# Later steps for the placement pieces, and VectorE casts at steps 10 to 15, in a vision attention kernel

**Profiler page.** How to read it: one execution, slowest core, us unless ns; L and a number is a source line. 1 busy time by engine, 2 the same in 40 slices (tenths; PEclk the granted TensorE clock), 3 DMA queues, 4 the chain that set the end, 5 groups by cost and what they waited for, 6 DMA issues and landing times.

```text
span 4183.2 us, 76041 instructions
## 1 busy us (share of the span) xinstructions
PE 3804.5 (91%) x26064; PEld 2272.1 (54%) x26064; DVE 3465.9 (83%) x5742; ACT 2886.8 (69%) x5922; POOL 1327.9 (32%) x1068
## 2 busy tenths in 40 slices
PE   7998989899898998989899898999989899898974
PEld 2655646465464655646465564645646465564653
DVE  7879879788897979889798897979889798897972
ACT  5857768586775858667586776858677586776842
POOL 1123405142241523405142241523305142241426
PEclk9999999999999999999999999999999999999976
DMA  5000203021030300203021020301203021020001
GB/s 99 12 19 21 53 9 68 18 56 29 10 60 16 62 23 26 51 9 61 15 49 27 8 54 14 55 20 23 44 6 55 14 44 26 5 51 14 19 22 31
DMA packets 174775, 136.04 MB, mean 33 GB/s; under 512 B 78463, under 2 KB 153675, under 8 KB 174408
## 3 DMA queue, kind: packets, MB, share of 16 engines
q0 software_dynamic: 43728, 76.65, 10.3%
q1 hardware_dynamic: 129990, 53.55, 5.2%
q10 hardware_dynamic: 690, 0.98, 0.1%
HBM read 89.84 MB, written 60.40 MB: 36 GB/s over the span
## 4 chain that ended last, share of the span: by engine, by line
PE 55%; DVE 27%; issue 9%; ACT 8%; POOL 1%; DMA 0%; SPq 0%; DVEq 0%; POOLq 0%; ACTq 0%
PE ps L773 17%; PE ps L736 15%; DVE att L1472 7%; PE ps L613 5%; DVE att L1470 5%; PE ps L627 4%; PE ps L713 3%; PE ps L701 3%; PE ps L642 2%; PE ps L793 2%; DVE flat L1204 2%; ACT att L1044 2%; ACT th L936 2%; ACT att L1041 1%; DVE st L1169 1%
## 5 line engine op out<-in xcount | busy, mean ns | idle before, releaser
L1472 DVE TENSOR_TENSOR att<-att 128x785 f16<-128x785 f32 x1600 | 1549.7, 977 | 150.6 <-ACT att L1044 89.2
L1044 ACT ACTIVATE att<-ps 128x785 f32<-128x785 f32 x1600 | 1327.3, 832 | 313.4 <-PE ps L736 263.2
L773 PE MATMUL ps<-att,v 128*128 128x393 f16 (+1 forms) x6400 | 1346.3, 333 | 37.6 <-DVE att L1472 18.2
L736 PE MATMUL ps<-kA 128*128 128x393 f16 (+1 forms) x3200 | 1058.0, 331 | 34.7 <-ACT att L1044 18.5
L736 PE MATMUL ps<-kB,kA 128*128 128x393 f16 (+1 forms) x3200 | 1058.1, 331 | 0.0
L575 POOL DMA_INDIRECT out_dram<-fo,fidx x560 | 700.0, 1250 | 1055.8 <-DVE fo L1518 804.2
L563 POOL DMA_INDIRECT expert_records<-rec,slot x400 | 478.3, 1196 | 1211.4 <-DVE slot L1375 1094.4
L773 PEld LDWEIGHTS ps<-att,v 128*128 128x128 f16 x6400 | 585.8, 98 | 457.0 <-DVE att L1472 60.7
L1470 DVE CAST att<-att 128x785 f16<-128x785 f32 x1008 | 591.4, 587 | 84.2 <-ACT att L1044 47.2
L1041 ACT ACTIVATE att<-ps 128x785 f16<-128x785 f32 x592 | 493.5, 834 | 163.7 <-PE ps L736 159.1
L736 PEld LDWEIGHTS ps<-kA 128*128 128x128 f16 x3200 | 312.4, 98 | 308.7 <-ACT att L1044 51.3
(11 more groups left out here) (193 smaller groups left out, 3603.3 us busy)
## 6 DMA issues: line engine op xcount, KB each, us to landing
frec<-expert_records SPq DMA_DIRECT2D x70, 528.0 KB
xpa<-in_x_dram POOLq DMA_DIRECT2D x30, 784.0 KB
xpb<-in_x_dram POOLq DMA_DIRECT2D x30, 784.0 KB
out_dram<-rec SPq DMA_DIRECT2D x16, 768.0 KB
out_dram<-fo,fidx POOLq DMA_INDIRECT x560
expert_records<-rec,slot POOLq DMA_INDIRECT x400
expert_records<-fillrec POOLq DMA_DIRECT2D x1, 2112.0 KB, 14.9
att<-in_L_ffn_w_dram SPq DMA_DIRECT2D x2, 512.0 KB
```

The lines of the kernel that those rows point to most:

```text
L736: last = nc.tensor.matmul(dst, kA[:, P * m:P * m + P], keys[:, u * UQ + off:u * UQ + off + n], start=keys is kA, stop=keys is kB)
L773: last = nc.tensor.matmul(dst, v3[:, m, 0:2 * D], part[:, k % HR, off:off + n], start=m == 0 and part is eh, stop=m == NT - 1 and part is el)
L1044: nc.scalar.activation(e32[:, g % ER, :], pair(2 * (g % 2)), ACT.Exp, scale=float(D) ** -0.5, accum_out=rs[:, m, u:u + 1]).then_inc(s_exp, 1)
L1472: nc.vector.tensor_tensor(el[:, g % HR, :], e32[:, g % ER, :], eh[:, g % HR, :], ALU.subtract).then_inc(s_el, 1)
```

**Old kernel.**

- time, median of 3 runs: 4184.24 us (4178.86 to 4184.78)
- span of the profiled execution: 4183.2 us
- TensorE matmul busy: 3804.5 us (91%)
- VectorE busy: 3465.9 us (83%)
- ScalarE busy: 2886.8 us (69%)
- GpSimd busy: 1327.9 us (32%)
- chain of waits that ended last: TensorE 55%, VectorE 27%, issue 9%, ScalarE 8%

**Reference program.**

```python
h = _L0_tok_ref(x, ...)                                     # unfold 3x3, relu, sigmoid gate, project
h = concatenate([cls_tok, h], axis=1)                       # (16, 3137, 64)
h = h + _L0_attn_ref(_layernorm(h))                         # softmax(k k^T / 8) k
h = h + _L0_ffn_ref(_layernorm(h), gate_w, ...)             # experts, below

idx = argmax(probs, axis=-1)
pos = (cumsum(one_hot, axis=0) * one_hot).sum(-1) - 1
kept = pos < C
buf = zeros((E, C, D)).at[idx, pos_safe].set(x, mode='drop')
hmid = relu(einsum('ecd,edf->ecf', buf, w1) + b1[:, None, :])
ybuf = einsum('ecf,efd->ecd', hmid, w2) + b2[:, None, :]
y_tok = ybuf[idx, pos_g] * (prb * kept)[:, None]
```

**Patch.** At steps 10, 11, 12, 14 and 15 of each attention, ScalarE's second exponential (L1041) gives way to VectorE's cast (L1470). Step 13 stays as it was, since 13 % 4 is 1. The pieces of the placement other than `place_shift` go to later steps, from 13 to 30 before to 17 to 38 now. Their work and their order stay.

```diff
     def twice(g):
-        return g < 16 or g % 4 == 1
+        return g < 10 or g % 4 == 1
...
-            PLACE = {12: place_shift, 13: place_tiles, 14: place_ends, 15: place_record, 17: place_late,
-                     19: place_rows, 21: place_mine, 22: place_slots, 24: place_experts, 26: place_onehot,
-                     28: lambda b: place_bias(0), 30: place_table}
+            PLACE = {12: place_shift, 17: place_tiles, 18: place_ends, 19: place_record, 21: place_late,
+                     23: place_rows, 25: place_mine, 26: place_slots, 29: place_experts, 32: place_onehot,
+                     35: lambda b: place_bias(0), 38: place_table}
```

**Outcome.** New time over old: 1.0075, so slower.

The changed kernel took 4214.21 us (median; 4209.74 to 4216.91) beside 4183.09 us of the kernel before: a ratio of 1.0075, 95% interval 1.0057 to 1.0092. The profiled execution has a span of 4208.0 us, 24.8 us more than before.

A forecast was written before the change was run, and what follows sets the result against it. VectorE was taken as the limit from step 16 on, ScalarE as setting the pace at steps 10 to 12. 4184 + 8 (casts) + 6 (record load) gave about 4198 us, slower by 0.3%, between 4172 and 4222.

The forecast's parts named there:

- Casts against idle time: VectorE, from step 10: 2.9 us of added casts against 2.45 us of regained idle time, about 0.5 us an attention, 8 us in all.
- the pieces keep their work: Placement pieces on VectorE: same work as before, only moved from steps with some room to steps with none.
- The record load: TensorE's turn at step 53: load out near 1422.7 us, records late by 0.5 to 1 us; 0.4 us an attention, 6 us.
- The other side: VectorE fills all 2.37 us, load lands in time: 1.2 us gained an attention, 4166 us; faster by over 0.2% given 0.13.

**Why the forecast's direction held and its size was too small.**

**The main cause.** From step 16 to past step 44 VectorE has hardly a gap, before and after: 19.28 of 20 us busy before, 19.35 after. The change adds work to it and gives back too little idle time. Over steps 9 to 44 an attention took 64.63 us in place of 63.49. VectorE's work in it grew by 3.32 us (62.13 for 58.81) and its idle time (gaps of over 0.06 us) fell by 2.18 us (2.50 for 4.67). That is 1.14 us, 17.1 us in 15 attentions, of the 24.8 us that the profiled execution is longer. With the five casts alone the same stretch grew by 0.89 us and the kernel took 4201.97 us. With those of steps 10 and 11 alone it shrank by 0.18 us, and 0.47 and 0.30 us of idle time were left at steps 12 and 13, where all five leave 0 and 0.09. So the third cast, of step 12, can still be paid from idle time (0.59 against 0.68 us), while those of steps 14 and 15, where the pieces had left no gap, cost their full 1.17 us. That is an estimate from these two runs; it gives 0.90 us for the five, and 0.89 were measured.

**Casts against idle time: right in kind, less than half in size.** The forecast set 2.9 us of casts against 2.45 us of regained idle time, 0.5 us an attention. The measured pair is 3.3 and 2.2, or 1.14 us, and both terms missed by about as much. Of the wait before step 10 the forecast gave back one exponential, about 0.7 us, and that was exact (2.37 to 1.66 us), the rest being ScalarE's copies of the keys. Step 11 gave 0.61 us, not 0.91, and step 13 gave 0.21, not 0.3. The forecast took ScalarE for the only one that sets the pace there. Freed of its second exponential, ScalarE stands for 0.65 us at step 11 until TensorE has made the scores, and VectorE still waits 0.30 us behind it. The other term is "the pieces keep their work": with the casts alone VectorE's work in the stretch grew by 2.97 us, with the move by 3.32. Moved alone, with no cast added, the pieces made VectorE 9.7 us busier in the whole, and the kernel took 4214.91 us, as they also left steps 14 and 15, which ScalarE paces, with 0.49 and 0.54 us idle. The casts fill these gaps when both are done. So casts and pieces cost 18 and 31 us alone, and 31 us together.

**The record load: the mechanism is real, but it cost nearly nothing here.** The forecast had the slots 5.8 us later, the load near 1422.7 us, TensorE half a microsecond to one short of its records at step 53, and 6 us for it. The slots came 6.5 us later and the load 5.5 us later, counted from the start of the attention. The load landed in 3.8 us (median) and went out 4.76 us before the turn on average, since the turn itself was 1.4 us later, not 0.5. TensorE's waits for it grew from 32.6 to 33.7 us in the whole execution. The room is gone, though. With VectorE relieved of five casts at steps 18 to 34 and the pieces left late, TensorE waited 1.2 us an attention for the load and the kernel took 4201.70 us. With the pieces then put back to their old steps it took 4187.69 us.

**What the forecast had no term for.** The token mixing, which the diff leaves alone, took 74.78 us on average in place of 74.27, 7.6 us of the 24.8, and steps 0 to 9 took 3.3 us more in sum. The length of a mixing is one of a few values between 73.2 and 76.2 us, by where the granted clock of TensorE falls from 2.4 to 1.2 GHz: where it first falls 44.0 to 45.2 us after the start of the mixing, the mixing takes 74.8 us in both kernels, and where 45.3 to 45.6 us after it, 73.2 to 73.3. Steps 0 to 9 take about 0.6 us more where 6.8 us of them are at the half clock, as in 11 of 15 attentions after and 5 of 15 before. With two casts alone, steps 9 to 44 were 2.7 us shorter in sum and the kernel still 5 us slower, with 6.3 us more in the mixings. The Trainium skill, TensorE: Matmul & The Clock Gate, section "What's actually happening", says that the clock's monitor runs freely and does not start anew with the kernel; by that, a change in the length of an attention moves the mixings against it. The seven traces agree: the first fall comes anywhere from 31.4 to 45.6 us into the same work, and the mean mixing is 74.0 to 74.8 us for unchanged code. No run moved the clock alone. So it is measured where these 10.9 us are and that they go with the clock, but it is argued that the length of the attention decides which lengths come up.

**The other side, and luck.** It was said that VectorE might fill all of the 2.37 us. It filled 0.71. That the time lies within the stated range of 4172 to 4222 us is in part luck: 6 us were counted for the load, which cost 1.1, and 10.9 us came from stretches for which there was no term.

What stays open: the profiled execution, at 4209.74 us, is the shortest of the changed kernel's four, so that some 6 us of the median's 31 were in no trace.

**What to carry to other kernels.**

Before work goes to the engine that is full in the next stretch, add up its idle time at exactly those steps, and count only the part that lasts until the next engine sets the pace: here 2.1 us were given back of the 4.1 us that stood in the trace at steps 10 to 16. A step with room, paced by another engine, is the place for small pieces; taken out of it, they leave a gap there and cost their full time where they go. And a piece that ends in an index or a flag has a deadline behind other queues (scatter, load, turn): measure the room of that chain, as it shows in no time until it is used up, and then it holds the next change.

The Trainium skill, Perfetto Trace Analysis, section "Optimization Strategy", says that the most-contended engine can change over a kernel. This trace agrees: ScalarE paces steps 10 to 13 and VectorE steps 16 to 44, while the totals of the profile's page put TensorE first with 91%.

**What was not expected of the hardware.**

**VectorE's casts are longer beside some of GpSimd's DMA issues.** Moving the pieces lengthened some instructions that had not changed, and shortened others. The cast of step 30, behind `place_experts`, is the clearest. VectorE and then GpSimd of the changed kernel, timeline:

```profile
1394.07 0.42 DVE L1383 TENSOR_REDUCE ejf<-ehot 128x32 f32<-128x256 f32 x1
1394.53 0.81 DVE L1470 CAST att<-att 128x785 f16<-128x785 f32 x1
```

```profile
1393.97 0.97 POOL L563 DMA_INDIRECT expert_records<-rec,slot  x1 [0.30 <-issue]
1395.24 0.97 POOL L563 DMA_INDIRECT expert_records<-rec,slot  x1 [0.30 <-issue]
```

It takes 0.81 us in the mean of 15 attentions, beside 0.57 us before. (The cast of step 47 went the other way, from 0.71 to 0.56 us.) With the pieces moved alone, all high-part casts together took 1.6 us more. The small cast at the end of `place_table` doubled; its duration (minimum, median, maximum in ns) before and then after:

```profile
L1401 DVE CAST ej<-ejf x16: 180/181/233, 390.1 to 4071.9; 128x32 int32<-128x32 f32 x16
```

```profile
L1401 DVE CAST ej<-ejf x16: 232/365/367, 399.4 to 4096.9; 128x32 int32<-128x32 f32 x16
```

In the kernel before, 69 of the 1008 high-part casts took over 0.05 us more than the median, and all 69 are among the 600 that overlap one of GpSimd's DMA instructions; of the 408 casts that overlap none, not one did. In the changed kernel it is 61 of 559 against 0 of 529. Most casts beside such an instruction keep their length, then (the small cast above overlaps one before and after, and doubled only after), and what singles out the others is open. The subtractions, which have two inputs, never lengthened: 833 of the 1600 in the kernel before overlap such an instruction, and the longest of all took 982 ns beside a mean of 977. The Trainium skill, GPSIMD Engine Reference, section "Specifications", says that GpSimd's SBUF interfaces are shared with VectorE, with contention for instructions in a 2-port mode or with two SBUF inputs. That the casts lengthen beside GpSimd alone agrees with a shared interface, though no run shows in which mode they ran; the subtractions, with two SBUF inputs, show no such thing here.

**TensorE's half clock comes back with every image.** Each of the 15 mixings has 10.2 to 13.7 us at half the clock in the kernel before, and 10.2 to 17.1 us in the changed one, and one image's mixing is up to 3 us longer than another's for the same work.
